# Wider TensorE streams: scores, router logits and value products of an attention and expert kernel

**Profiler page.** How to read it: one execution, slowest core, us unless ns; L and a number is a source line. 1 busy time by engine, 2 the same in 40 slices (tenths; PEclk the granted TensorE clock), 3 DMA queues, 4 the chain that set the end, 5 groups by cost and what they waited for, 6 DMA issues and landing times.

```text
span 732.4 us, 13324 instructions
## 1 busy us (share of the span) xinstructions
PE 597.5 (82%) x3738; PEld 482.0 (66%) x3739; DVE 452.7 (62%) x1449; ACT 329.3 (45%) x861; POOL 272.7 (37%) x274
## 2 busy tenths in 40 slices
PE   5678999999999989899998999842313999999960
PEld 4356876767757667588767687531213999999960
DVE  7425373674858759646858764475554667676745
ACT  3263345446364466343454533434412555555530
POOL 7201024131242325610742616243562444444440
PEclk9576588999999899865989955655555999999995
DMA  7800000000000000000000000000112122222219
GB/s 163 240 2 1 0 1 1 1 0 1 1 1 1 1 0 16 15 1 1 29 1 13 20 1 30 0 15 15 34 51 65 52 68 63 67 65 64 64 30 339
DMA packets 34576, 28.13 MB, mean 38 GB/s; under 512 B 6823, under 2 KB 30265, under 8 KB 34528
## 3 DMA queue, kind: packets, MB, share of 16 engines
q1 hardware_dynamic: 24288, 16.45, 8.1%
q0 software_dynamic: 4352, 8.47, 3.5%
q10 hardware_dynamic: 5888, 2.62, 1.3%
HBM read 16.36 MB, written 11.67 MB: 38 GB/s over the span
## 4 chain that ended last, share of the span: by engine, by line
PE 59%; DVE 13%; issue 7%; DMA 7%; POOL 6%; ACT 6%; SPq 1%; DVEq 1%; POOLq 0%; ACTq 0%
PE pS L847 9%; PE pO L866 8%; PE pO L1069 5%; PE pG L783 5%; POOL expert_rows L1751 3%; PE pS L1056 3%; PE pO L857 2%; PE pA L1056 2%; DVE x_tok L1349 2%; DVE cacc L1185 2%; PE pG L945 2%; PE pG L813 2%; PE pA L840 2%; PE pA L843 2%; PE pA L841 2%
## 5 line engine op out<-in xcount | busy, mean ns | idle before, releaser
L847 PEld LDWEIGHTS pS<-qT,xact 32*128 32x128 f32 x512 | 72.9, 215 | 32.9 <-issue 30.0
L847 PE MATMUL pS<-qT,xact 32*128 32x128 f32 x512 | 86.7, 316 | 0.0
L866 PE MATMUL pO<-vext,PT 128*128 128x33 f32 x512 | 78.9, 304 | 3.6 <-DVE PT L1244 3.6
L866 PEld LDWEIGHTS pO<-vext,PT 128*128 128x128 f32 x512 | 76.4, 228 | 8.0 <-DVE PT L1244 4.7
L1751 POOL DMA_INDIRECT expert_rows<-xrow,slot x64 | 65.9, 1029 | 36.1 <-issue 15.9
L541 ACT ACTIVATE D<-pA 128x512 f32<-128x512 f32 x64 | 37.9, 594 | 83.2 <-PE pA L843 82.6
L1743 POOL TENSOR_TENSOR var<-var,mhalf 128x16 f32<-128x16 f32 x16 | 49.4, 3090 | 62.4 <-DVE var L1276 61.9
L1743 POOL TENSOR_TENSOR rs<-rs,mhalf 128x4 f32<-128x4 f32 x16 | 16.4, 1022 | 140.6 <-DVE rs L1362 85.7
L1244 DVE TENSOR_TENSOR PT<-pS,D 128x512 f32<-128x512 f32 x64 | 44.0, 687 | 27.2 <-PE pS L847 20.2
L706 ACT ACTIVATE sz<-pA,b1f 128x128 f32<-128x128 f32 x144 | 41.2, 369 | 30.5 <-PE pA L1056 30.5
L706 ACT ACTIVATE sx<-pS,b1f 128x128 f32<-128x128 f32 x144 | 41.2, 369 | 30.1 <-PE pS L1056 30.1
(11 more groups left out here) (323 smaller groups left out, 1373.4 us busy)
## 6 DMA issues: line engine op xcount, KB each, us to landing
vs<-expert_rows SPq DMA_DIRECT2D x36, 65.0 KB, 1.8
vext<-expert_rows SPq DMA_DIRECT2D x36, 65.0 KB
x_tok<-in_x SPq DMA_DIRECT2D x8, 256.0 KB, 6.4
w<-in_L_ffn_W SPq DMA_DIRECT2D x1, 2048.0 KB, 10.1
w<-in_L_ffn_W SPq DMA_DIRECT2D x8, 256.0 KB, 7.1
xT<-expert_out SPq DMA_DIRECT2D x4, 512.0 KB, 5.2
out<-x_tok ACTq DMA_DIRECT2D x8, 256.0 KB, 6.3
expert_rows<-xrow,slot POOLq DMA_INDIRECT x64, 2.3
```

The costliest lines, as they stand in the source:

```text
L847: last = mm(pS[h % 2][:, P * b:P * b + P], xact2[t % 2][q:q + DH, f, b, :], qT2[t % 2][q:q + DH, f, b, :], start=True, stop=True)
L866: last = mm(pO[b // 2][:, o:o + DE], PT[:, h % 2, b, :], vext2[t % 2][:, b, h, :], start=False, stop=(h % HPH == HPH - 1), skip_group_chec ...
```

**Old kernel.**

- median of 3 runs: 745.35 us (740.99, 745.35, 765.18)
- span of the profiled execution, first to last instruction: 732.4 us
- lowest of the three runs less that span: 8.6 us
- PE matmul busy, share of the span: 597.5 us, 82%
- DVE, ACT, POOL busy: 452.7, 329.3, 272.7 us
- mean granted TensorE clock over the span: 0.811

**Computes.**

```python
# block 1, per head of 32 channels
logD = where(mask, lc[i] - lc[j] + ig[j], -inf);  D = exp(logD - m)
Cmat = (q @ k.T) * D
norm = maximum(abs(Cmat.sum(-1)), exp(-m))
h_cell = (Cmat / (norm + EPS)) @ v
# block 2: one scalar score a token, softmax over the sequences s <= t
Q = tanh(H @ fc_w.T + fc_b);  e = Q @ score_w
C[t] = sum(softmax(e[:t+1]) * H[:t+1])
# block 3: router, two experts of eight a token
logits = xt @ Wr + br
out = sum(weights * (gelu(xe @ W1[e] + b1[e]) @ W2[e] + b2[e]))
```

**Change tried.** Three groups of products get more moving columns. Nothing changes place: every engine issues the same instructions in the same order with the same waits.

- `attn_score`: the one column of `scw` is repeated 128 times; each sequence writes 128 equal columns, and DVE reads the first of each 128.
- `logits`: the eight columns of `wr` are repeated 16 times; DVE reads the first eight of each 128.
- `values`: the 33 columns are streamed three times (`COPIES`), 99 columns in one product. One of the three copies lands on the head's own columns; the other two land on columns of the same bank that nobody reads. For this the second sequence of a bank moves from column 132 to column 380 (`FARB`), and `out_copy` reads two pieces of 132 columns. `streamed` works out the three places: steps of 132 columns, or 124 at the head nearest to the other sequence's columns.

```diff
--- before.py
+++ after.py
@@ -48,6 +48,8 @@
 REGION = TOK + ROWS
 XW = C + 2
 MOE_TILES = 2 * TOK // ROWS + E
+FARB = 512 - HPH * DE
+COPIES = 3
 UNROLL = 8
 OUTS = 4
 WBUFS = 4
@@ -545,8 +547,9 @@
                 act.wait_ge(sem("half_ready"), 2 * t + f + 1)
                 after(act, "hn_ready", 2 * (t - 1) + f + 1)
                 for k in range(2):
-                    nc.scalar.activation(osb[:, f, 2 * k:2 * k + 2].rearrange("p b h d -> p (b h d)"),
-                                         pO[k][:, 0:2 * HPH * DE], ACT.Copy).then_inc(sem("half_copied"), 1)
+                    nc.scalar.activation(osb[:, f, 2 * k:2 * k + 2].rearrange("p b h d -> p b (h d)"),
+                                         bass.AP(pO[k], 0, [[512, P], [FARB, 2], [1, HPH * DE]]), ACT.Copy
+                                         ).then_inc(sem("half_copied"), 1)
 
             def square(t, f):
                 act.wait_ge(sem("half_copied"), 4 * t + 2 * f + 2)
@@ -854,17 +857,22 @@
                     pe.wait_ge(sem("state_ready"), t + 1)
                 after(pe, "half_copied", 4 * t + 2 * f)
                 for b in range(B):
-                    last = mm(pO[b // 2][:, (b % 2) * HPH * DE:(b % 2 + 1) * HPH * DE], qpT[:, f, b, :],
+                    last = mm(pO[b // 2][:, (b % 2) * FARB:(b % 2) * FARB + HPH * DE], qpT[:, f, b, :],
                               KVm[:, f * B + b, :], start=(b % 2 == 0), stop=False, skip_group_check=True)
                 last.then_inc(sem("state_used"), 1)
 
+            def streamed(b, hh):
+
+                apart = HPH * DE - (DE // 4 if hh == (0 if b % 2 else HPH - 1) else 0)
+                lo = FARB + hh * DE - (COPIES - 1) * apart if b % 2 else hh * DE
+                return bass.AP(pO[b // 2], lo, [[512, P], [apart, COPIES], [1, DE]])
+
             def values(t, h):
 
                 pe.wait_ge(sem("weighted"), NH * t + h + 1)
                 for b in range(B):
-                    o = (b % 2) * HPH * DE + (h % HPH) * DE
-                    last = mm(pO[b // 2][:, o:o + DE], PT[:, h % 2, b, :], vext2[t % 2][:, b, h, :], start=False,
-                              stop=(h % HPH == HPH - 1), skip_group_check=True)
+                    last = mm(streamed(b, h % HPH), PT[:, h % 2, b, :], bc(vext2[t % 2][:, b, h, :], 1, COPIES),
+                              start=False, stop=(h % HPH == HPH - 1), skip_group_check=True)
                 if h % HPH == HPH - 1:
                     last.then_inc(sem("half_ready"), 1)
 
@@ -895,7 +903,8 @@
                 bank, written = claim(pe, s, "score")
                 taken(pe, s, "fc")
                 for b in range(B):
-                    last = mm(bank[:, b:b + 1], qat[:, b, :], scw[:, :], start=True, stop=True)
+                    last = mm(bank[:, P * b:P * b + P], qat[:, b, :], scw[:, :].broadcast_to([C, P]), start=True,
+                              stop=True)
                 last.then_inc(written, 1)
 
             def rows_turn(s):
@@ -909,7 +918,8 @@
                 bank, written = claim(pe, s, "logit")
                 taken(pe, s, "tT")
                 for b in range(B):
-                    last = mm(bank[:, E * b:E * b + E], xtT[:, b, :], wr[:, :], start=True, stop=True)
+                    last = mm(bank[:, P * b:P * b + P], xtT[:, b, :], bc(wr[:, :], 1, P // E), start=True,
+                              stop=True)
                 last.then_inc(written, 1)
 
             def counts(s):
@@ -1320,7 +1330,7 @@
             def softmax_in(s):
 
                 bank, read = arrived(dve, s, "score")
-                v.tensor_copy(esc[:, :], bank[:, 0:B]).then_inc(read, 1)
+                v.tensor_copy(esc[:, :], bank[:, :].rearrange("p (b n) -> p b n", b=B)[:, :, 0]).then_inc(read, 1)
                 taken(dve, s, "score")
                 v.tensor_tensor_scan(emax[:, :], esc[:, :], esc[:, :], NEG, ALU.max, ALU.max
                                      ).then_inc(sem("softmax_chain"), 1)
@@ -1374,7 +1384,7 @@
             def route_logits(s):
 
                 bank, read = arrived(dve, s, "logit")
-                v.tensor_tensor(lg[:, :, :], bank[:, 0:B * E].rearrange("p (b e) -> p b e", b=B), bc(brb[:, :], 1, B),
+                v.tensor_tensor(lg[:, :, :], bank[:, :].rearrange("p (b e) -> p b e", b=B)[:, :, 0:E], bc(brb[:, :], 1, B),
                                 ALU.add).then_inc(read, 1)
 
             def router(s):
```

**Predicted.** PE was taken as the bound in the steps, 140 us of them at 1.2 GHz. 105.8 us less there times 0.45 is 47.6 us, less 3.5 and 1 for costs is 43, from 741 to 698 us; range 683 to 727.

**Outcome.** New time over old: 0.937, so faster.

The changed kernel takes 692.32 us, median of 4 runs (686.20 to 694.91), against 750.86 us for four runs of the kernel before: ratio 0.937, 95% interval 0.926 to 0.948. It is 6% faster. The profiled execution of the changed kernel took 686.2 us with a span of 684.4; it is the shortest of the four.

A forecast was written before the change was run, and what follows sets the result against it.

The forecast's parts named there:

- 315, 424 and 103: Lower-clock stretches starting at these us in the steps (30.73, 37.55, 13.65 us); all forecast to go, 81.9 us.
- short falls at the ends of steps: Five short 1.2 GHz stretches where steps end, 27.3 us; half forecast to go, 13.7 us, bounds 0 and 27.
- The first stretch: Lower-clock stretch from 59 us, 30.72 us long; a third forecast to go, 10.2 us, bounds 0 and 25.
- The price: In the steps, each us at the lower clock was taken to cost 0.45 us of time.
- The added streaming: Cost of added columns: 3.5 us charged for 64 values calls, 1 us for scores and logits in the drain.
- ACT's copy in two pieces: Output copy: with DVE's reads bounded by 0 and 5 us, taken as 0.
- What lies around the span: Whole execution: 8.6 us added to the profiled span of 732.4, giving the base of 741 us.
- the columns do not move the clock: Rival for PE's clock: only costs remain, 741 to 751 us, or no change at 745; chance 0.10.
- busy-PE form: Version of the 0.10 rival: PE's clock follows whether PE has work, so added columns win nothing.
- A long stretch that remains: Rival: a fall at a step's end keeps PE slow through the following step, 716 us; chance 0.20.
- The wide stream over three broken pieces: Rival in values: broken output streams at half rate, 165 ns more per matmul, 84 us, giving 777 us; chance 0.05.
- more goes than forecast: Rival in the steps: all 140 us at the lower clock but the first 10 go, 683 us; chance 0.10.

The follow-up runs named there:

- scores_only: Kernel before with logits and scores of 128 columns, values still with 33; 718.8 us, ratio 0.969 to the kernel before.
- values_only: Kernel before with 99-column values and the moved output layout, logits of 8 columns and scores of 1; 694.8 us, ratio 0.935 to the kernel before.
- masked: Kernel after plus unread 512-column products at the start and in PE's waits, query-key scores over 128 rows by masked queries; 671.6 us, ratio 0.916 to before.
- masked_narrow: Kernel before (narrow columns) with query-key scores over 128 rows by masked queries and two unread 512-column products at the start; 677.2 us, ratio 0.915.
- copies2: Kernel before with values alone widened, to two copies (66 columns), scores and logits narrow; 715.3 us.
- layout_only: Kernel before with only the moved output columns and the two-piece copy, all products narrow; 739.4 us, ratio 0.996 to the kernel before.
- thrice: Kernel before with values as three separate 33-column products, each with its own weight load, scores and logits narrow; 937.5 us.
- start_only: Kernel after plus two unread 512-column products ahead of chunk 0's gate columns; 682.5 us, ratio 0.934 to the kernel before.

**Why the prediction was right, point by point.**

The mechanism and the size were right: forecast 698 us, measured 692.3, and 686.2 for the profiled execution, which is what the sum was made for. But the gain came out by errors that cancel, and that is luck.

- **What goes.** The forecast took away 105.8 us of lower time; 119.5 went between the two profiles (140.0 to 20.5). 315, 424 and 103 went whole, as said. Of the 27.3 us in short falls at the ends of steps half was to go; 10.2 us in three short falls are left, so 17 went. The first stretch was to lose a third and lost two (30.72 to 10.24, and 10.24 again in the second profile of the kernel after). How long it lasts goes with where it begins, too: from 57.3 it is 23.89 us with narrow values (scores_only) and 10.24 with wide ones, from 59.0 it is 30.72 with narrow values and 23.90 with wide ones (values_only, the same work in step 0: scores begin in step 3). Both profiles of the kernel after are the shortest executions of their sets (686.2 and 683.0), and the others hold more: a span of 692.4 us at a mean clock of 0.881 is 164.8 us at the lower level over the whole span, 684.4 at 0.896 is 142.4. No trace shows where these 22 us lie.
- **The price.** 0.45 was too high. Within the kernel before it is 0.37 to 0.40; from before to after 45.8 / 119.5 = 0.38, with the cost of the columns already in it. The step that failed is the comparison of step 5 with the mean of 4 and 6: step 6 is a lighter step at any clock. After the change steps 4, 5 and 6 take 50.89, 50.98 and 46.89 us at nearly one clock (0.97, 0.97 and 1.00). Against step 4 alone it would have been (64.23 - 52.67) / (37.3 - 8.4) = 0.40. The parts compared by PE's time (46% and 41%) were too dear as well: at the upper level PE waits again, busy for 333.99 of 358.90 us in the second profile after against 388.88 of 407.80 before, and what it saves is partly given to waits. The 41% also set a call behind 32-row scores (0.92) against one behind 128 rows (1.57); the like one is 0.81, 48% less.
- **The added streaming.** As forecast. A call of values takes 0.81, 0.84 and 0.87 us with 33, 66 and 99 columns: 66 columns add once what the prediction charged for the last matmul of a call, 55 ns, and the seven ahead of it show none. Logits and scores gain 0.08 and 0.09 us, near the 0.1 charged. For 64 calls that is 3.5 us of PE's time, but not as much of the kernel's: the "rest" rises by 2.0 us from before to after at a price of 0.40 and by nothing at 0.38, and masked, with wide columns, has 0.4 us more than masked_narrow. So 0 to 2 by these profiles where 4.5 was charged. The prediction's own 115 ns for 33 columns hold the 0.11 us behind 32-row scores; it is 101 without. ACT's copy in two pieces, taken at nothing, takes the 388 ns of before.
- **What lies around the span.** Taken as 8.6 us from the lowest run shown; it is 686.2 - 684.4 = 1.8 in the execution after and was the same in runs of the kernel before (734.49 us with a span of 732.7). So the profiled execution before took about 734, was itself quicker than the three runs shown, and the base of 741 was 7 us too high.

Together: 734.2 - 119.5 x 0.38 = 688.8 with the measured terms, against 686.2 measured; 2.2 us were gained outside the steps. 48.0 us were gained where 43 were forecast: 13.7 us more of lower time went, worth 6 at 0.45, and each of the 119.5 brought 0.07 less, 8 in all, in which the costs charged apart with 4.5 are contained.

The rivals. That the columns do not move the clock is ruled out by values_only, scores_only and copies2 against layout_only, and its busy-PE form by thrice. A long stretch that remains did not come in the two profiles of the kernel after; values_only fits that, as it falls at 250 us and comes back. In the longer executions, with their 22 us more at the lower level, it may have come; that stays open. The wide stream over three broken pieces is hidden: eight matmuls take 0.06 us more than with one piece of 33 columns, where this rival had 0.165 us more for each of 512. The Trainium skill, "PSUM — Partial Sum Buffer", section "Specifications (TRN2)", says that access patterns that are not contiguous slow matmuls a good deal. These matmuls show no such cost. That more goes than forecast came half true for the clock (119.5 of the rival's 130 us) and was paid back by the lower price.

What stays open: which activity the chip weighs. Columns for each weight load and rows of the array both moved the clock, and zeros counted like data. That one quantity, the part of the array in use, lies behind both is argued, not shown. For the rows a rival is untested: with 128-row scores the 0.40 us a head go in which PE changes over to 32 rows and back, and no run has the one without the other. Why start_only's median lies 9.3 us below that of the kernel after, when 10.24 us at 0.40 are worth 4, is open as well; that the longer executions hold more in the first stretch would explain it, but no trace shows it. Why each of the short falls comes where it does was not tried.

**What to carry to other kernels.**

A stretch in which PE is busy to the last hundredth and its clock is low is not at its bound: look at what the products ahead of the fall use of the array, in columns and in rows. Where a 128x128 float32 weight load sets the pace (112 ns a matmul here), wider streams are nearly free (0.06 us for 66 more columns in a call of eight matmuls) and can hold the clock, as can full rows, while more products cost their full pace; a price per us at the lower level is best taken from many runs of one kernel, since steps that look alike may not be. Raise the clock only where PE ends the waits: here the drain gained nothing from it.

**What was not expected of the hardware.**

Changing between products of 128 and of 32 rows cost 0.09 us ahead of the scores, 0.20 us from their start to the next product and 0.11 us in that one, at the upper level, 64 times. Scores over 32 rows, with these changes beside them, went with the low clock as much as narrow columns did: with 128 rows the lower time fell from 140.0 to 27.1 us and no column was added.
